# Row sums of an attention's softmax by accumulating DMA transfers

**Trace summary.** How to read it: one execution, slowest core, us unless ns; L and a number is a source line. 1 busy time by engine, 2 the same in 40 slices (tenths; PEclk the granted TensorE clock), 3 DMA queues, 4 the chain that set the end, 5 groups by cost and what they waited for, 6 DMA issues and landing times. The chain is left out here.

```text
span 2689.7 us, 32565 instructions
## 1 busy us (share of the span) xinstructions
PE 2585.6 (96%) x11093; PEld 1876.5 (70%) x11093; DVE 2100.1 (78%) x2952; ACT 1662.8 (62%) x1914; POOL 2182.8 (81%) x1109
## 2 busy tenths in 40 slices
PE   7887999799999999999999999999999999996998
PEld 3334777677777777777777777777777777774877
DVE  6867666588888888888888888888888888887365
ACT  2334232477767766776777677677767776775165
POOL 2534899299989998998899899889988998998466
PEclk9998999999999999999999999999999999998999
DMA  2002655100000000000000000000000000002721
GB/s 72 0 0 83 155 170 169 42 5 5 12 16 5 9 5 17 5 12 1 20 9 5 17 5 9 4 17 5 13 7 15 9 5 9 0 5 65 253 71 56
DMA packets 76404, 92.66 MB, mean 34 GB/s; under 512 B 9342, under 2 KB 64881, under 8 KB 75986
## 3 DMA queue, kind: packets, MB, share of 16 engines
q1 hardware_dynamic: 73266, 83.36, 10.6%
q0 software_dynamic: 2976, 7.22, 0.8%
HBM read 64.43 MB, written 27.04 MB: 34 GB/s over the span
## 5 line engine op out<-in xcount | busy, mean ns | idle before, releaser
L1930 DVE TENSOR_TENSOR at_top<-at_psum_s,at_top 128x512 f32<-128x512 f32 x960 | 662.1, 690 | 213.9 <-ACT at_prob L1837 192.5
L1837 ACT ACTIVATE at_prob<-at_psum_s 128x1024 f32<-128x1024 f32 x512 | 521.4, 1018 | 451.0 <-PE at_psum_s L883 449.6
L2058 POOL TENSOR_TENSOR at_p_lo<-at_prob,at_p_hi 128x1024 fp32r<-128x1024 f32 x256 | 615.6, 2405 | 2.0 <-ACT at_p_hi L1851 2.0
L1919 DVE TENSOR_TENSOR at_prob<-at_prob,at_psum_m 128x1024 f32<-128x1024 f32 x512 | 603.2, 1209 | 0.0
L1843 ACT ACTIVATE at_prob<-at_prob 128x1024 f32<-128x1024 f32 x512 | 537.8, 1050 | 10.1 <-DVE at_prob L1919 6.9
L2087 POOL TENSOR_TENSOR at_acc<-at_acc,at_prob 128x1024 f32<-128x1024 f32 x189 | 453.0, 2397 | 83.0 <-ACT at_prob L1843 72.1
L1752 PE MATMUL at_psum_o<-at_prob,at_v 128*128 128x512 f32 x1024 | 481.8, 593 | 2.3 <-DVE at_oT_lo L1951 1.4
L2091 POOL TENSOR_TENSOR at_acc<-at_acc,at_prob 128x1024 f32<-128x1024 f32 x189 | 454.2, 2403 | 0.0
L881 PE MATMUL at_psum_s<-at_q_hi,sw_gate_up_hi 128*128 128x512 f32 x1024 | 403.1, 394 | 5.2 <-DVE sw_gate_up_lo L1911 5.2
L882 PE MATMUL at_psum_s<-at_q_lo,sw_gate_up_hi 128*128 128x512 f32 x1024 | 401.3, 392 | 0.0
L883 PE MATMUL at_psum_s<-at_q_hi,sw_gate_up_lo 128*128 128x512 f32 x1024 | 400.8, 391 | 0.0
(11 more groups left out here) (348 smaller groups left out, 4603.9 us busy)
## 6 DMA issues: line engine op xcount, KB each, us to landing
ef_gate_up<-in_ef_gate_up SPq DMA_DIRECT2D x8, 1024.0 KB, 12.8
at_wq_split<-lf_pieces SPq DMA_DIRECT2D x8, 512.0 KB, 3.0
at_wk_split<-lf_pieces SPq DMA_DIRECT2D x8, 512.0 KB, 3.7
at_wv_split<-lf_pieces SPq DMA_DIRECT2D x8, 512.0 KB, 3.0
at_wo_split<-lf_pieces SPq DMA_DIRECT2D x8, 512.0 KB, 4.1
ef_down<-in_ef_down SPq DMA_DIRECT2D x8, 512.0 KB, 12.6
ef_rows_in<-ef_zeros SPq DMA_DIRECT2D x23, 128.5 KB, 7.0
ef_rows<-ef_rows_in SPq DMA_DIRECT2D x23, 128.5 KB, 2.1
```

Source lines behind the costliest of these rows:

```text
L1837: nc.scalar.activation(pair(u, c, half), psum_s[:, 2 * half:2 * half + 2, :], ACT.Copy).then_inc(kept, 1)
L1919: nc.vector.tensor_tensor(part, part, psum_m[:].unsqueeze(1).to_broadcast([P, 2, BT]), ALU.subtract).then_inc(shifted, 1)
L1930: nc.vector.tensor_tensor(top[:, u % 2, :], psum_s[:, t, :], top[:, u % 2, :], ALU.max).then_inc(maxed, 1)
L2058: nc.gpsimd.tensor_tensor(p_lo[:, at, :], part, p_hi[:, at, :].bitcast(F32), ALU.subtract).then_inc(p_lo_ready, 1)
```

**Starting point.**

| what | before |
|---|---|
| time, median of 3 runs (lowest to highest) | 2697.06 us (2696.79 to 2697.7) |
| profiled execution, its span | 2689.7 us |
| TensorE busy over the span | 2585.6 us (96%) |
| GpSimd busy over the span | 2182.8 us (81%) |
| VectorE, ScalarE busy | 2100.1 us (78%), 1662.8 us (62%) |
| one `split_lo` (x256) | 2405 ns |
| one addition of a half (x189 and x189) | 2397 and 2403 ns |
| first addition of a unit (x63) | 2403 ns |
| DMA traffic over the span | 92.66 MB, mean 34 GB/s |

**Task.**

```python
scores = jnp.einsum('bqhd,bkhd->bhqk', q, k) / jnp.sqrt(jnp.float32(HEAD_DIM))
attn = jax.nn.softmax(scores, axis=-1)
out = jnp.einsum('bhqk,bkhd->bqhd', attn, v).reshape(B, S, NUM_HEADS * HEAD_DIM)
return _mxfp4_matmul(out, wo_codes, wo_scales) + bo
```

**Patch.** The accumulator `acc2` and its additions on GpSimd go. A new tile `sums` holds four key tiles' width (128 x 2048). Per unit SyncE starts one plain DMA that copies the first chunk of probabilities into `sums`; for each of the other three chunks GpSimd starts two accumulating DMAs (one per half) that add the chunk into `sums` in place, each waiting for the one before on the same half. In the next unit's first step GpSimd folds `sums` in two operations into `acc`. On GpSimd `split_lo` comes first in each step. On TensorE `sum_rows` goes behind the weighing of its step, SyncE's weight loads are put into an order by step, and a chunk is free to be overwritten once its transfer has landed. The last unit is still summed by VectorE. The `ones` tile moves into `top`, and a few semaphores are merged.

```diff
+            sums = sb("at_sums", [P, KPC, BT])
...
+            def wait_sums(eng, u, c, half):
+                if c == 0:
+                    eng.wait_ge(sums_begun, 16 * (u + 1))
+                else:
+                    eng.wait_ge(sums_added[half], 16 * (u * (CH - 1) + c))
+
             def probabilities_read(eng, c):
                 eng.wait_ge(pv_done, (U - 2) * CH + c + 1)
-                eng.wait_ge(summed, ((U - 2) * CH + c + 1) * 2)
+                for half in range(2):
+                    wait_sums(eng, U - 2, c, half)
+
+            def sums_half(half):
+                return sums[:, 2 * half:2 * half + 2, :]
...
+                    def begin_sums(u):
+                        sp.wait_ge(exp_done, 2 * u * CH + 2)
+                        if u >= 1:
+                            sp.wait_ge(folded, 2 * u)
+                        sp.dma_start(sums[:], prob[u % 2][:, 0:KPC, :]).then_inc(sums_begun, 16)
+
+                    for s in range(STEPS):
+                        h, t = divmod(s, NB * CH)
+                        if t == 3 and h + 1 < NH:
...
+                        u, c = divmod(s - SUB, CH)
+                        if c == 0 and 0 <= u < U - 1:
+                            begin_sums(u)
...
-                        if c == 2 and 2 <= u < U + 2:
-                            sum_rows(u - 2)
...
+                        if c == 2 and 2 <= u < U + 2:
+                            sum_rows(u - 2)
...
                         if u >= 2 and half == 0:
                             act.wait_ge(pv_done, (u - 2) * CH + c + 1)
-                            act.wait_ge(summed, ((u - 2) * CH + c + 1) * 2)
+                        if u >= 2:
+                            wait_sums(act, u - 2, c, half)
                         act.wait_ge(scored, n + 1)
                         nc.scalar.activation(pair(u, c, half), psum_s[:, 2 * half:2 * half + 2, :],
...
-                    def add_up(u, c):
-                        n = 2 * (u * CH + c)
-                        if c == 0:
-                            pool.wait_ge(exp_done, n + 2)
-                            if u >= 1:
-                                pool.wait_ge(sum_ready, u)
-                            nc.gpsimd.tensor_tensor(acc2[:], pair(u, c, 0), pair(u, c, 1), ALU.add).then_inc(summed, 2)
-                            split_lo(u, c)
-                        else:
-                            pool.wait_ge(exp_done, n + 1)
-                            pool.wait_ge(summed, n)
-                            nc.gpsimd.tensor_tensor(acc2[:], acc2[:], pair(u, c, 0), ALU.add).then_inc(summed, 1)
-                            split_lo(u, c)
-                            pool.wait_ge(exp_done, n + 2)
-                            pool.wait_ge(summed, n + 1)
-                            nc.gpsimd.tensor_tensor(acc2[:], acc2[:], pair(u, c, 1), ALU.add).then_inc(summed, 1)
-                        if c == CH - 1:
-                            pool.wait_ge(summed, n + 2)
-                            if u >= 1:
-                                pool.wait_ge(w_ready, jobs["sum", u - 1] + 1)
-                            nc.gpsimd.tensor_tensor(acc[:], acc2[:, 0], acc2[:, 1], ALU.add).then_inc(sum_ready, 1)
-
-                    nc.gpsimd.memset(ones[:], 1.0).then_inc(bo_steps, 1)
+                    def add_half(u, c, half):
+                        pool.wait_ge(exp_done, 2 * (u * CH + c) + half + 1)
+                        wait_sums(pool, u, c - 1, half)
+                        pool.dma_start(sums_half(half), pair(u, c, half), accum_op=ALU.add
+                                       ).then_inc(sums_added[half], 16)
+
+                    def fold(u):
+                        for half in range(2):
+                            wait_sums(pool, u, CH - 1, half)
+                        nc.gpsimd.tensor_tensor(sums_half(0), sums_half(0), sums_half(1), ALU.add).then_inc(folded, 1)
+                        pool.wait_ge(folded, 2 * u + 1)
+                        if u >= 1:
+                            pool.wait_ge(w_ready, jobs["sum", u - 1] + 1)
+                        nc.gpsimd.tensor_tensor(acc[:], sums[:, 0, :], sums[:, 1, :], ALU.add).then_inc(folded, 1)
...
-                        if 0 <= eu < U - 1:
-                            add_up(eu, ec)
+                        if 0 <= eu < U:
+                            split_lo(eu, ec)
+                        if ec == 0 and 1 <= eu < U:
+                            fold(eu - 1)
+                        if ec >= 1 and 0 <= eu < U - 1:
+                            add_half(eu, ec, 0)
+                            add_half(eu, ec, 1)
                         if eu == U - 1:
-                            split_lo(eu, ec)
                             if ec == CH - 1:
                                 for piece in range(4):
                                     split_shared(piece)
```

More of the change, by code:

```diff
@@ L1564, in attention @@
         bo_steps = semaphore("at_bo_steps")
-        bo_added = semaphore("at_bo_added")
         w_ready = semaphore("at_w_ready")
@@ L1596, in attention @@
             v_hi, v_lo = (sb(f"at_v_{part}", [P, len(split_at), 2 * HD], F32R) for part in ("hi", "lo"))
-            ones = sb("at_ones", [P, P])
             p_hi, p_lo = (sb(f"at_p_{part}", [P, PAIR_ROOM, BT], F32R) for part in ("hi", "lo"))
@@ L1601, in attention @@
             row_top = sb("at_row_top", [P, KPC])
-            acc2 = sb("at_acc2", [P, 2, BT])
+            ones = top[:, 0, 0:P]
+            sums = sb("at_sums", [P, KPC, BT])
             acc = sb("at_acc", [P, BT])
@@ L1616, in attention @@
             exp_done = semaphore("at_exp_done")
-            summed = semaphore("at_summed")
-            sum_ready = semaphore("at_sum_ready")
+            sums_begun = semaphore("at_sums_begun")
+            sums_added = [semaphore(f"at_sums_added{half}") for half in range(2)]
+            folded = semaphore("at_folded")
             inverted = semaphore("at_inverted")
@@ L1625, in attention @@
             oT_lo_ready = semaphore("at_oT_lo_ready")
-            shared_loaded = semaphore("at_shared_loaded")
             paired_jobs = [n for n in range(KT // 2) if 2 * n in split_at]
@@ L1664, in _ @@
                     load_o(sp, 0)
-                    for h in range(NH):
-                        if h + 1 < NH:
+                    def begin_sums(u):
[6 more added lines that the diff above has]
+                        if t == 3 and h + 1 < NH:
@@ L1667, in _ @@
                             sp.wait_ge(w_ready, jobs["k", h, NB - 1] + 1)
                             load_qk(sp, 1, h + 1)
-                        if h % 2 == 0 and h // 2 + 1 < NH // 2:
+                        if t == 9 and 1 <= h < NH:
+                            sp.wait_ge(w_ready, jobs["out", h * NB - 1, 1] + 1)
+                            load_o(sp, h)
+                        if t == 10 and h + 1 < NH:
+                            sp.wait_ge(w_ready, jobs["q", h, NB - 1] + 1)
+                            load_qk(sp, 0, h + 1)
@@ L1670, in _ @@
+                        if (t == 7 and h == 0 or t == 9 and h % 2 == 0 and h >= 2) and h // 2 + 1 < NH // 2:
                             sp.wait_ge(w_ready, jobs["v", h // 2, KT // 2 - 1] + 1)
                             load_v(sp, h // 2 + 1)
[L1672 to L1677, removed]
+                        u, c = divmod(s - SUB, CH)
@@ L1678, in _ @@
+                        if c == 0 and 0 <= u < U - 1:
+                            begin_sums(u)
                     sp.dma_start(shared.whole_router[:], w["ef_router"].rearrange("(c p) n -> p c n", p=P)
-                                 ).then_inc(shared_loaded, 16)
+                                 ).then_inc(loaded, 16)
                     probabilities_read(sp, 2)
                     sp.dma_start(whole_gate_up.rearrange("p (c n) -> p c n", c=NC),
-                                 w["ef_shared_gate_up"].rearrange("(c p) n -> p c n", p=P)).then_inc(shared_loaded, 16)
+                                 w["ef_shared_gate_up"].rearrange("(c p) n -> p c n", p=P)).then_inc(loaded, 16)
@@ L1765, in sum_rows @@
                         claim(key)
-                        pe.wait_ge(sum_ready, u + 1)
+                        pe.wait_ge(folded, 2 * (u + 1) if u < U - 1 else 2 * u + 1)
                         for t in range(TPB):
@@ L1782, in _ @@
                     pe.wait_ge(bo_steps, 1)
-                    nc.tensor.matmul(psum_o[:, 0:D], ones[:], v_bias[:], start=True, stop=True).then_inc(bo_steps, 1)
+                    nc.tensor.matmul(psum_o[:, 0:D], ones, v_bias[:], start=True, stop=True).then_inc(bo_steps, 1)
                     project(0, 0, 0)
@@ L1958, in add @@
                         if u == 0 and half == 0:
-                            dve.wait_ge(bo_added, 1)
+                            dve.wait_ge(bo_steps, 4)
                         for j in range(2):
@@ L1995, in last_sums @@
                         dve.wait_ge(w_ready, jobs["sum", u - 1] + 1)
```

(12 more changed lines are left out.)

**Effect.** Slower: a run takes 0.62% more time than it did.

| | before | after |
|---|---|---|
| time, median (lowest to highest, 4 runs each) | 2696.98 us (2696.79 to 2697.7) | 2715.06 us (2711.96 to 2717.07) |
| ratio, 95% interval | | 1.0062 [1.0049, 1.0075] |
| profiled execution, its span | 2689.7 us | 2715.1 us |
| GpSimd busy | 2182.8 us | 1618.6 us |
| DMA traffic | 92.66 MB | 356.95 MB |

The kernel got slower by 0.6%. GpSimd was relieved of 564 us of work and the kernel did not get faster by it. The page of the kernel after: busy time of the engines, the DMA queues (packets, MB, share of 16 engines' span), two groups on GpSimd (busy, mean ns | idle ahead of them), and the new transfers (KB each, median us to landing).

A forecast was written before the change was run, and what follows sets the result against it. The prediction took TensorE to bound the attention stretch; with the new chain hidden, 5 us of saved weight-load waits gave 2697 - 5 = 2692 us, range 2684 to 2850.

The forecast's parts named there:

- TensorE is the limit and GpSimd is not: Attention stretch: TensorE busy 499.8 and 499.4 of 500 us bounds the kernel; GpSimd is busy only 447 and 449.
- Weight loads wait 19.8 us for the low part of the probabilities, of which 5 to 6 are real and will be saved: TensorE weight loads in attention: 43 waits, 19.8 us in all; a quarter to a third real, 5 to 6 us saved.
- A round takes 5.5 us, from 3.4 us of transfer for 1 MB: Each 1 MB accumulation round: 3.4 us of all DMA engines plus some 2 us issue and landing, 5.5 us.
- The chain of 25.3 us fits into a unit of 30.3 us: Each unit's fold 3.6, start transfer 5.2 and three rounds 16.5 us make 25.3 us, hidden inside 30.3 us.
- The strongest way to slower: Accumulation at half rate: chain 32 to 33 us, GpSimd blocks before its split, about 2840 us; nearly as likely as hidden.
- slower by over 0.2%: Whole-kernel outcome of being slower than before by more than 0.2%, given chance 0.43.
- Moving the transposes behind the weighing costs TensorE nothing: Row-sum transposes on TensorE, placed behind their step's weighing: claimed cost nothing.

**Why the prediction was wrong.**

The kernel became slower, 2715.06 against 2696.98 us. The main cause: the new serial chain of each unit (fold, start transfer of 1 MB, three rounds of accumulation, fold again) takes 28.5 to 29.9 us, and TensorE's shortest units take 27.5. The row sums come late, and TensorE waits for them, at the end of a run of three short units (8.0 us in eight waits) and once more behind the last unit (4.5 us). With all six accumulating transfers left out the kernel took 2701.9 us, with plain copies of the same bytes 2702.0, with one round fewer 2701.2: 13 to 14 of the 18 us are the chain's. They are not the traffic's: with TensorE's transposes of the row sums one step later, which gives the chain slack, the 63 units took 1929.6 us with all accumulations and 1929.3 without. Of the other 5 us, 3.2 come with the row-sum transposes placed behind the weighing, 1.7 are given back by the relief of GpSimd, and what is left, some 3.5 us, stands at the end of the attention, where the profiled executions differ in the granted clock; its cause stays open.

- "TensorE is the limit and GpSimd is not": right. With GpSimd at 216 of 500 us and few transfers, TensorE was no faster than before.
- "Weight loads wait 19.8 us for the low part of the probabilities, of which 5 to 6 are real and will be saved": mis-sized. The waits went, and one unit in eight shortened, from 27.76 to 27.55 us, 1.7 us in all (the kernel before against the changed one without accumulating transfers). The matmuls behind those weight loads had themselves waited only twice, 1.5 us. How much relief of GpSimd alone, in the old order, would give was not run.
- "A round takes 5.5 us, from 3.4 us of transfer for 1 MB": mis-sized. It took 6.5 to 6.8 us. An accumulation costs the DMA engines twice a copy: the same 205.43 MB took 39.7% of their span accumulated and 19.6% copied, and a half of 512 KB landed in 5.3 us against 3.7.
- "The chain of 25.3 us fits into a unit of 30.3 us": this is the step that failed. It took 28.5 to 29.9 us from fold to fold in the short units (27.5 to 28.2 in the last run of them, where TensorE did not wait), and 30.3 is a mean over units of 27.5 to 35 us. Even the right round, put against the mean, would have looked hidden. The deadline is set by the shortest units in a row: three of 27.5 to 27.8 us use up the slack, the long unit behind them gives it back. That is why the loss is 9 to 10.5 us over the 63 units and not 63 times something.
- "The strongest way to slower: half rate, a round of 7 us or more, GpSimd blocks ahead of its split, 63 units times 2.3 us, 2840 us": the half rate was right, and a chain that is too long was right. The path and the price were not. The split was hardly ever late (0.3 us of waits for it are left), the wait went through the fold to the transposes of the row sums. The sum compared with the mean unit as well, and three rounds of 7 us make 3.6 + 5.2 + 21 = 29.8 us, still inside that mean; the 32 to 33 us need rounds of about 8. The outcome, slower by over 0.2%, had been given the highest chance of the three, 0.43, but for a path that did not occur.
- "Moving the transposes behind the weighing costs TensorE nothing": wrong. The kernel before with that alone took 2706.4 against 2696.7 us. Ahead of the weighing the transposes filled a time in which the unit's first weighing has to wait for VectorE to read the unit before out of PSUM; behind it TensorE idles there in seven units (six times 0.53 us, once 0.88), and these units take 0.45 us longer. Besides, the weight loads of the weighing wait longer for the low part (30.9 against 19.8 us). The changed kernel's relief of GpSimd pays part of this back: 3.6 to 5.3 of 6.8 us over the units.
- Left out of the prediction: the end of the attention. The last accumulation shares the DMA engines with a weight load of 1 MB and its fold starts 9.2 us after the issue, where TensorE has no scores left to cover it: it waits 4.5 us. The stretch behind the last unit boundary is 4.5 us longer than without accumulations, and 8.0 longer than in the kernel before; part of the remaining 3.5 us goes with a granted clock of 0.83 in place of 1.00, whose cause stays open.

The Trainium skill, page "Collectives: The Full Stack", section "The bandwidth ceiling: the fold count and why AG ≠ RS ≠ AR", explains for ring collectives that ReduceScatter runs at about half the rate of AllGather, because an addition in the DMA engines reads two sources and a copy one. Carried over to transfers inside one core, the ratio agrees with the shares of 39.7% and 19.6%; that the second read is the reason was not tested here.

The Trainium skill, page "SBUF — State Buffer", section "Who interferes with whom", says that DMA never contends with a compute engine. The kernel's time agrees: 2702.0 us with 198 MB of copies from GpSimd and 2701.9 us without.

**What to carry to other kernels.**

A background chain has to fit the shortest iterations in a row, not the mean one: lay its length beside each iteration's, and add up what the short ones leave over until a long one repays it. An accumulation by DMA cost twice a copy here and each round pays issue and landing again, so three dependent rounds of 1 MB are some 20 us of latency although the DMA engines are busy only two thirds of the time. A wait of weight loads is not yet a wait of matmuls: look whether the matmuls waited too. And an operation moved out of the way may have filled a wait that was there anyway, so that its move costs by itself: time each part of a change alone.

**What the runs showed of the hardware.**

- The same packets accumulated and copied: 39.7% and 19.6% of the 16 DMA engines' span, and 5.3 and 3.7 us from issue to landing of 512 KB.
- 198 MB of copies beside a TensorE that is busy for 498.95 of 500 us made no difference to it (2702.0 and 2701.9 us).
- The granted clock at the end of the attention was 0.83 in the profiled execution of some kernels and 1.00 in that of others. The kernel after, whose last unit boundary is at 2441.0 us:

```profile
2440.00:2450.00 10.00, 9.01 (x32) 5.84 (x33) 7.11 (x13) 5.74 (x9) 5.96 (x5) 0.83 1.01 189
2450.00:2460.00 10.00, 6.56 (x21) 3.67 (x19) 3.68 (x4) 6.13 (x7) 3.54 (x3) 0.83 0.87 195
```

against the kernel before in the same part (its boundary is at 2423.8 us):

```profile
2420.00:2430.00 10.00, 7.10 (x36) 4.93 (x35) 6.41 (x11) 6.39 (x8) 9.71 (x5) 1.00 0.11 16
2430.00:2440.00 10.00, 7.78 (x31) 4.59 (x32) 8.58 (x11) 8.99 (x12) 9.92 (x6) 1.00 0.22 90
```

It fell to 0.83 as well in the changed kernel without accumulating transfers, in the one with plain copies and in the two with the transposes of the row sums one step later. It stayed at 1.00 in the changed kernel with one round of accumulation fewer and in the kernel before with the transposes behind the weighing. So it does not take the chain to lower it. It goes with the 44.3 us that became 47.8 even without accumulations. Each kernel was profiled once, so this may differ between executions of one kernel; why it fell is open.
